# Sort pass of a graph network: the one-hots' block numbers and the unmasked ranks in PSUM instead of SBUF

### What is the reference?

```python
h = jnp.maximum(_layernorm(x, axis=-1), 0.0)
x = x + _L0_gnn_ref(h, edge_index, edge_attr_70, ...)   # segment_sum(s * f, src)
h = jnp.maximum(_layernorm(x, axis=-1), 0.0)
x = x + _L1_gnn_ref(h, edge_index, ...)                 # segment_sum(xt[row] * norm, dst)
```

### What was edited?

The block numbers 0 to 48, which the two one-hots are compared with, are copied once into a PSUM bank, and the one-hots read them there. The add of the running base writes its sum back over `pre` in PSUM, where the masking multiply then reads it; the multiply's product goes to SBUF as before. TensorE, which writes `pre`, now waits also for the multiply of two groups earlier (`rank_b`).

```diff
+        ps_iota = s.bank("ps_iota")
...
         (row_cast, rank_a, rank_b, run_ready, hot_ready, prefix_ready, row_bits_b, row_bits_c, row_bits_e, row_ready,
-         fields_ready, filled_s, x_in, pool_step) = s.sems(
+         fields_ready, filled_s, x_in, pool_step, iota_ready) = s.sems(
...
-                    iota_v = c.iota[:, 0:nb].unsqueeze(1).to_broadcast([P, G, nb])
+                    iota_v = ps_iota[:, 0:nb].unsqueeze(1).to_broadcast([P, G, nb])
...
-                    v.tensor_tensor(rank[:, u, :, :, :], pre[u][:, :, :].rearrange("p k (g b) -> p k g b", b=nb),
+                    before = pre[u][:, :, :].rearrange("p k (g b) -> p k g b", b=nb)
+                    v.tensor_tensor(before, before,
                                     run[:, :, :].unsqueeze(2).to_broadcast([P, 2, G, nb]), ALU.add).then_inc(rank_a, 1)
...
                     v.tensor_tensor(rank[:, u, :, :, :].rearrange("p k g b -> p k (g b)"),
-                                    rank[:, u, :, :, :].rearrange("p k g b -> p k (g b)"), hot[:, u, :, :],
-                                    ALU.mult).then_inc(rank_b, 1)
+                                    pre[u][:, :, :], hot[:, u, :, :], ALU.mult).then_inc(rank_b, 1)
...
+                v.tensor_copy(ps_iota[:, 0:nb], c.iota[:, 0:nb]).then_inc(iota_ready, 1)
+                dve.wait_ge(iota_ready, 1)
                 run_groups(dve, groups, 2, body, peel=1)
...
                     wait(pe, run_ready, at.g(1 - U))
+                    wait(pe, rank_b, at.g(1 - U))
                     t.matmul(pre[u][:, :, :], c.earlier_b[:, :], hot[:, u, :, :], start=True, stop=False)
```

More of the change, by code:

```diff
@@ L449, in sort_phase @@
         (row_cast, rank_a, rank_b, run_ready, hot_ready, prefix_ready, row_bits_b, row_bits_c, row_bits_e, row_ready,
-         fields_ready, filled_s, x_in, pool_step) = s.sems(
+         fields_ready, filled_s, x_in, pool_step, iota_ready) = s.sems(
             "row_cast rank_a rank_b run_ready hot_ready prefix_ready row_bits_b row_bits_c row_bits_e row_ready "
-            "fields_ready filled_s x_in pool_step")
+            "fields_ready filled_s x_in pool_step iota_ready")
         groups = C // G
```

### What does the profiler show before the change?

How to read it: one execution, slowest core, us unless ns; L and a number is a source line. 1 busy time by engine, 2 the same in 40 slices (tenths; PEclk the granted TensorE clock), 3 DMA queues, 4 the chain that set the end, 5 groups by cost and what they waited for, 6 DMA issues and landing times. The chain is left out here.

```text
span 8670.7 us, 194488 instructions
## 1 busy us (share of the span) xinstructions
PE 4983.3 (57%) x44832; PEld 4148.8 (48%) x44833; DVE 5234.4 (60%) x18608; ACT 3812.9 (44%) x11245; POOL 6235.7 (72%) x6844
## 2 busy tenths in 40 slices
PE   0222222222388888888874544445554488878887
PEld 0111111111277777777763444444444466657776
DVE  6666666666677777777766222222222377778888
ACT  3000000000277777777762222222222355558887
POOL 0777777777377777777762777777777766669998
PEclk9999999999999999999996555555555588889999
DMA  4222222222153333333350222222222233338887
GB/s 154 56 57 56 57 56 57 56 57 56 43 172 81 81 81 81 81 81 81 81 76 20 79 80 79 79 80 79 80 79 79 81 72 71 73 70 209 207 207 196
DMA packets 904036, 762.90 MB, mean 88 GB/s; under 512 B 352948, under 2 KB 810867, under 8 KB 903988
## 3 DMA queue, kind: packets, MB, share of 16 engines
q1 hardware_dynamic: 692698, 392.17, 18.2%
q0 software_dynamic: 188224, 341.43, 13.5%
q10 hardware_dynamic: 23066, 28.74, 1.0%
HBM read 479.93 MB, written 281.95 MB: 88 GB/s over the span
## 5 line engine op out<-in xcount | busy, mean ns | idle before, releaser
L1357 POOL DMA_INDIRECT rows_by_target<-send_msg,send_want x1708 | 1640.2, 960 | 666.3 <-issue 519.1
L1022 POOL DMA_INDIRECT layer_bt<-table_b,layer_row x1708 | 1619.1, 948 | 649.8 <-issue 514.0
L592 POOL DMA_INDIRECT rows_by_source<-sort_edge,sort_row_i x1612 | 1563.6, 970 | 686.9 <-issue 479.1
L1421 PE MATMUL send_ps_x<-lut_x,send_hot_t 128*128 x5124 | 896.5, 364 | 1065.0 <-ACT send_msg L1382 1051.6
L1421 PEld LDWEIGHTS send_ps_x<-lut_x,send_hot_t 128*128 128x128 bf16 x5124 | 685.9, 139 | 1230.1 <-issue 1176.7
L1401 DVE COPY send_msg<-send_ps_x 128x384 f32<-128x384 f32 x427 | 238.0, 557 | 1598.9 <-DMA rows_by_target<-send_msg,send_want 1598.9
L553 PE MATMUL sort_pre<-sort_hot,earlier_b 128*128 128x392 bf16 x403 | 204.2, 507 | 1536.2 <-DVE sort_hot L491 1536.2
L1203 PE MATMUL layer_ps_ag<-lut,layer_hot_t 128*128 x5124 | 871.1, 277 | 312.4 <-DVE layer_prod L1113 305.6
L573 ACT ACTIVATE sort_edge<-sort_lo 128x12 f32 (+1 forms) x403 | 87.5, 217 | 1919.0 <-DMA sort_edge<-edge_attr 1873.5
L1786 POOL TENSOR_SCALAR target_hot<-iota,target_dest,target_weight 128x128 f32<-128x128 f32 x902 | 784.1, 877 | 104.1 <-DVE target_weight L1874 97.2
L553 PEld LDWEIGHTS sort_pre<-sort_hot,earlier_b 128*128 128x128 bf16 x403 | 41.9, 104 | 1621.3 <-DVE sort_hot L491 830.8
(11 more groups left out here) (237 smaller groups left out, 13401.0 us busy)
## 6 DMA issues: line engine op xcount, KB each, us to landing
target_msg<-rows_by_target SPq DMA_DIRECT2D x451, 256.0 KB, 3.8
weights_row<-rows_by_target SPq DMA_DIRECT2D x451, 136.0 KB, 2.6
layer_row<-rows_by_source SPq DMA_DIRECT2D x427, 140.0 KB
target_line<-sources_by_target SPq DMA_DIRECT2D x451, 128.0 KB, 3.4
sort_edge<-edge_attr SPq DMA_DIRECT2D x402, 140.0 KB, 2.4
layer_bt<-table_b,layer_row POOLq DMA_INDIRECT x1708
rows_by_target<-send_msg,send_want POOLq DMA_INDIRECT x1708, 2.4
rows_by_source<-sort_edge,sort_row_i POOLq DMA_INDIRECT x1612, 2.3
```

Of the source, the lines that this page charges most:

```text
L592: nc.gpsimd.indirect_dma_start(c.rows_s[:, :], bass.IndirectOffsetOnAxis(row_i[:, q, 0, j:j + 1], 0), edge[:, q, j, :], None).then_inc(edg ...
L1022: nc.gpsimd.indirect_dma_start(bt[:, q, j, :], None, c.tab_b[0:pl.n, :], bass.IndirectOffsetOnAxis(row_i[:, q, j, DST:DST + 1], 0)).then_i ...
L1357: nc.gpsimd.indirect_dma_start(c.rows_d[:, :], bass.IndirectOffsetOnAxis(want[:, q, j:j + 1], 0), msg[:, q, j, :], None).then_inc(sent[q], 16)
L1421: last = t_.matmul(ps_x[t][:, j, 0:W], hot_t[:, t, j * P:(j + 1) * P], c.lut_x[:, bass.ds(blocks[j // UNIT[0]] * (3 * W) + k * W, W)], sta ...
```

### How fast was the old version?

| | before |
|---|---|
| time, median of 3 runs | 8676.89 us (8665.29 to 8678.0) |
| profiled execution: its own time, its span | 8672.47 us, 8670.7 us |
| busy: POOL, VectorE (DVE), TensorE (PE), ScalarE (ACT) | 6235.7, 5234.4, 4983.3, 3812.9 us |
| row writes of the sort pass (L592, POOL) | 1612 issues, 0.970 us mean, first at 197.2 us, last at 2250.8 us |
| from 1000 to 1600 us: busy POOL, DVE, PE, ACT | 456.46, 366.35, 156.53, 48.75 us |
| one-hots in that pass (L489, L491), mean of one | 352 ns, 355 ns |
| mean granted TensorE clock of the run | 0.848 |

### What happened to the run time?

About level: a run takes 0.21% less time than it did.

The changed kernel took 8652.0 us (median of 18 runs, 8647.05 to 8658.11) against 8668.9 us for the kernel before (18 runs beside it): a ratio of 0.9979, with a 95% interval of 0.9972 to 0.9987. It became faster by about 17 us; the forecast was no change, and 8652.0 us lies under the range.

A forecast was written before the change was run, and what follows sets the result against it. POOL's row-write issues were taken to bound the sort pass at 5.10 us a group, with VectorE's changes inside its idle time. The terms summed to 0 +/- 1 us, giving 8,676 us, between 8,656 and 8,692.

The forecast's parts named there:

- POOL bounds the pass, and VectorE has time to spare: Sort pass: POOL's four row-write issues set 5.10 us a group, while VectorE stands still 1.79 us in each.
- VectorE's operations change by some tens of ns at most: Sort pass: using PSUM costs or saves tens of ns in each of four VectorE operations, 0.1 us a group or less.
- TensorE's new wait: Sort pass: TensorE waits for a multiply that VectorE did before the one-hot of the same buffer; adds nothing.
- the single copy of the block numbers: One copy of the block numbers into PSUM, claimed to cost under 1 us.
- The long issue, 1.14 us instead of 0.96 and one in 16: POOL's row writes in the sort pass: about one issue in 16, one trip of the unrolled loop, takes 1.14 us.
- VectorE does not hold POOL up: Sort pass, at SBUF: issues at 1202.03 us (VectorE idle) and 1203.29 us (beside its work) both took 0.96 us.
- If all long issues were VectorE's doing, 18 us would go: Rival, POOL's issues in the sort pass: 18 us would go, to 8659 us; given little chance, faster overall 0.08.

### Why was the prediction wrong?

The main cause of the 17 us: before the change, about once in four groups an issue of POOL started while VectorE's masking multiply, with both its inputs in SBUF, still had some 0.32 us to run, and was held about 0.19 us. There were 98 such issues, 18.6 us together, on the engine that sets the pass's end. With one input in PSUM the multiply holds nothing. With the sum alone put back into SBUF the gain was gone (ratio to the kernel before 1.0002, 0.9993 to 1.0011, and 99 long issues again, the very first of the pass among them as in every kernel).

How long an issue is held goes by what is left of VectorE's operation when the issue starts. Before the change, with the block numbers alone in PSUM, with the sum alone in PSUM, and in the old kernel with VectorE made late, 691 issues in all are held; each is longer than 0.96 us by the time left of the multiply or one-hot less 0.11 to 0.13 us. So 0.32 us left costs 0.19 us, and 0.20 us left costs 0.07 us. The 198 issues of the old kernel that started with at most 0.10 us of the multiply left cost nothing.

- **POOL bounds the pass, and VectorE has time to spare: right.** POOL waited for its data 1.8 us in 1850 us after the change, and VectorE was still idle 1.74 us in each group.
- **VectorE's operations change by some tens of ns at most: right.** The add went from 566 to 575 ns, the multiply stayed at 559 ns, and the one-hots went from 352 and 355 to 349 and 351 ns. TensorE's new wait and the single copy of the block numbers cost nothing that can be seen: between 300 and 2150 us TensorE's waits at `pre` still end with a one-hot, 1366.1 us in all after and 1369.6 us before.
- **The long issue, 1.14 us instead of 0.96 and one in 16, belongs to the trip of POOL's unrolled loop: wrong, and this was the step that failed.** The period is that of VectorE's loop, which is unrolled by the same four groups. Its turn makes VectorE's next add 0.32 us late, and this shifts the multiply over the start of an issue. With POOL's program untouched the long issues vanished. With VectorE made late in every group of the old kernel, by a copy from PSUM to PSUM that nobody uses, the longer issues rose from 99 to 398 and the time to a ratio of 1.0037 (1.0024 to 1.005); the same copy in the new kernel left one.
- **VectorE does not hold POOL up, since an issue in its idle stretch and one beside its work both took 0.96 us: wrong, by too small a sample.** The issue beside its work started during the add, which reads one input in PSUM; an issue of 1.14 us just before them, at 1199.32 us, started under the multiply, which ran from 1199.07 to 1199.63 us. What counts is what VectorE is reading when an issue starts; the two issues to compare were the long one and whatever VectorE was doing just then.
- **If all long issues were VectorE's doing, 18 us would go: the size was right, the chance too low.** The sort pass of the profiled execution fell by 19.85 us. This rival was named, priced, and set aside with little chance; its price came from the true length and count of the long issues, so it was no luck.
- **The predicted time missed by 24 us, of which 8 us are the base.** The kernel before took 8668.9 us in the 18 runs beside the changed one, not 8676.89 us as in the first three; the change itself is the other 17 us.

The block numbers' move matters too, but only behind the other. With the sum in PSUM and the block numbers in SBUF, the freed POOL ran into the second one-hot, which held the next issue for 0.08 us: the pass took 2041.84 us, against 2033.75 us with both in PSUM and 2053.60 us with neither. With the block numbers alone in PSUM it took 2053.68 us. So the two halves don't add: the second is worth 0 by itself and 8 us after the first.

The traces show that a VectorE operation with two SBUF inputs delays an issue that starts under it with more than about 0.13 us still to run, and that one with an input in PSUM does not. That they meet at a port is the Trainium skill's reading, page "SBUF — State Buffer", section "Who interferes with whom": a VectorE instruction with two SBUF inputs takes its second input through a read interface that it shares with GpSimd, and so contends with a GpSimd instruction that reads SBUF, whichever starts first going first. The trace agrees on both orders: an issue that starts with 0.31 us of the multiply left takes 1.14 us instead of 0.96, and a multiply that starts 0.01 us behind an issue takes 0.59 us instead of 0.56. The multiply's wait is short: none took more than 0.60 us, though the issue before it lasted 0.96 us. The same section tells of a probe in which a tensor_tensor did not stall a DMA; here it held the issue of an indirect one by 0.18 us, and the measurement decides. That it is the reading of the row numbers in SBUF that is held wasn't tried on its own.

### What carries over to other kernels?

Where GpSimd's issues bound a stage, look at the few issues that are longer than the others, and at what VectorE was doing when each of them started, before putting their period down to GpSimd's own loop. An idle engine can still cost time if its operations meet the bounding engine's at the wrong moment. Moving one input of a two-input VectorE operation to PSUM (the sum of the add with it) cost 9 ns at most here and took the meeting away. Look at all such operations together: freeing the multiply alone moved the next issue under a one-hot, and 8 us of the gain were lost. A meeting costs something only when enough of the operation is left as the issue starts, here more than about 0.13 us; moving the operation in time instead was not tried.

### What was not expected of the hardware?

- VectorE's and GpSimd's operations hold each other up for only part of their length: but for the very first, only issues that started under a two-SBUF-input operation were longer, mostly by 0.06 to 0.21 us; a multiply that lay inside the later part of an issue and ended at most 0.10 us into the next, as in three groups of four before the change, cost nothing.
- The later part of an issue holds other operations of VectorE, with one input in SBUF. In the old kernel with VectorE made late, the small shifts and masks of the row numbers (128x8 int32) that began some 0.58 to 0.8 us into an issue, in 97 groups, ended 0.01 to 0.03 us ahead of its end: the first of them took up to 0.42 us instead of 0.17. Why these wait and the multiply and one-hots do not stays open.
- The turn of VectorE's loop, 0.32 us, was itself off the critical path; it cost 18.6 us only by changing where its operations fell against POOL's.
